# Feed-forward of a transformer layer: the router's matmuls in column groups, expert weights broadcast through DRAM, and rows turned by VectorE and DMA

## The diff under test

The router's matmuls use the weights (32 columns) as the stationary side and write one of four groups of 32 partitions each; tokens of a batch are ordered in 32x32 blocks in `y_raw`. VectorE turns the scores and the weights in 32x32 blocks; the weights go to DRAM and return broadcast over all partitions into `w_b`, three pairs of experts. The selection matmuls and the transposes of the weights on TensorE are gone. From batch 2 on, `rows_cut` turns the rows of a batch in blocks on VectorE, and 16 DMAs regroup them into `y_raw` (`rows_regrouped`); TensorE's `turn` and ScalarE's `take_rows` are left for batches 0 and 1. The router's part of a batch stands behind unit 4, not unit 1. The product with the bias rows is laid out anew, with the same number of matmuls.

```diff
@@ sync: DMAs
+            def weights_out(b):
+                kept = sp.snap(16 * b + 16)
+                sp.wait_ge(route_step, sp.snap(ROUTE_STEPS * b + ROUTE_STEPS))
+                sp.dma_start(w_dram[b], w_t).then_inc(w_stored, 16)
+                sp.wait_ge(w_stored, kept)
+            def weights_in(b, k):
+                rows = w_dram[b].rearrange("(t s) q -> s t q", t=TT)[2 * k:2 * k + 2]
+                for e in range(2):
+                    sp.dma_start(w_b[k][:, e].rearrange("p (t q) -> p t q", t=TT),
+                                 rows[e:e + 1].to_broadcast([P, TT, P])).then_inc(w_loaded[k], 16)
+            def rows_regrouped(b):
+                sp.wait_ge(y_cut, sp.snap(2 * b - 2))
+                sp.wait_ge(y_lo_set, b)
+                for j in range(4):
+                    for i in range(4):
+                        sp.dma_start(y_raw[32 * j:32 * j + 32, :, i * P:(i + 1) * P],
+                                     y_blk[32 * i:32 * i + 32, j]).then_inc(y_in, 16)
+            def rows_out(b):
+                sp.wait_ge(z2_set[TT - 1], sp.snap(b + 2))
+                sp.dma_start(y_res[:].rearrange("p t d -> p (t d)"), x1_dram[b + 1]).then_inc(y_res_loaded, 16)
                 sp.wait_ge(x1_set, sp.snap(b + BATCH + 2))
                 sp.dma_start(out[b], z[:]).then_inc(stored, 16)
+            def weights_ahead(b):
+                nb, made = sp.snap(b + 1), [sp.snap(b * (UNITS // 2) + k + 2) for k in range(2)]
+                weights_out(nb)
+                for k in range(2):
+                    for s in h_set:
+                        sp.wait_ge(s, made[k])
+                    weights_in(nb, k)
+            def ff_batch(b, ahead):
+                rows_regrouped(sp.snap(b + 1))
+                last_weights_in(b)
+                if ahead:
+                    sp.dma_start(y_tok.rearrange("p t d -> p (t d)"), x1_dram[b + 2]).then_inc(y_loaded, 16)
+                rows_out(sp.snap(b - 1))
+                weights_ahead(b)
@@ tensor: route
-                for q in range(TT):
-                    for d in range(DC):
-                        mm = pe.matmul(dst[:, q * P:(q + 1) * P], y_raw[:, d, q * P:(q + 1) * P],
-                                       w_g[:, d], start=(d == 0), stop=(d == DC - 1))
+                for d in range(DC):
+                    rows = y_raw[:, d].rearrange("p (i t c) -> p t i c", i=4, t=TT)
+                    for q in range(TT):
+                        mm = pe.matmul(dst[SLOTS * q:SLOTS * q + SLOTS, 0:P], w_g[:, d], rows[:, q],
+                                       start=(d == 0), stop=(d == DC - 1))
@@ tensor: ff_batch
-                        mm = pe.transpose(bank[4][0:EXPERTS, q * P:(q + 1) * P], w_tok[:, q], ident[:])
...
-                            turn(pe.snap(b + 1))
...
-                            route(pe.snap(b + 1), bank[5])
+                    if u == 4 and more and not first:
                         route(pe.snap(b + 1), bank[5])
...
-                        pe.matmul(bank[4 + e % 2][:], sel[:, e], w_rows, start=True, stop=True)\
-                          .then_inc(widened[e % 2], 1)
@@ scalar
-                act.copy(y_hi[:], y_raw[:]).then_inc(y_hi_set, 1)
+                for d in range(DC):
+                    op = act.copy(y_hi[:, d].rearrange("p (t i c) -> p t i c", t=TT, i=4),
+                                  y_raw[:, d].rearrange("p (i t c) -> p t i c", i=4, t=TT))
+                op.then_inc(y_hi_set, 1)
...
-                    act.copy(w_rows[0:EXPERTS], bank[4][0:EXPERTS, :]).then_inc(w_hi_set, 1)
-                    act.copy(w_rows[64:64 + EXPERTS], bank[4][0:EXPERTS, :]).then_inc(w_hi_set, 1)
+                    act.wait_ge(route_step, act.snap(ROUTE_STEPS * b + ROUTE_STEPS))
+                    act.copy(w_rows, w_t).then_inc(w_rows_set, 1)
...
-                    if u == (3 if first else 1) and more:
+                    if u == (3 if first else 5) and more:
                         odds_of(act.snap(b + 1))
@@ vector
-                dve.tensor_tensor(y_lo[:], y_raw[:], y_hi[:].bitcast(F32), ALU.subtract).then_inc(y_lo_set, 1)
+                for d in range(DC):
+                    tic = "p (t i c) -> p t i c"
+                    op = dve.tensor_tensor(y_lo[:, d].rearrange(tic, t=TT, i=4),
+                                           y_raw[:, d].rearrange("p (i t c) -> p t i c", i=4, t=TT),
+                                           y_hi[:, d].bitcast(F32).rearrange(tic, t=TT, i=4), ALU.subtract)
+                op.then_inc(y_lo_set, 1)
+            def rows_cut(b):
+                dve.wait_ge(y_loaded, dve.snap(16 * b + 16))
...
+                for d in range(DC):
+                    dve.transpose(y_blk[:, :, d].rearrange("p j (t c) -> p t j c", t=TT),
+                                  y_tok[:, :, d * P:(d + 1) * P].rearrange("p t (j c) -> p t j c", j=4)).then_inc(y_cut, 1)
...
+                then(dve.transpose(gate_t.rearrange("p t s -> p (t s)"), src[:, 0:P]))
...
+                then(dve.tensor_copy(w_tok_hi[:], twice[:, :, 0, 0:ROUTED]))
+                then(dve.tensor_tensor(twice[:, :, 2, 0:ROUTED], twice[:, :, 0, 0:ROUTED], w_tok_hi[:].bitcast(F32),
+                                       ALU.subtract))
...
+                then(dve.transpose(w_t, w_tok[:].rearrange("p t s -> p (t s)")))
@@ vector: ff_batch
-                            elif more:
-                                route(dve.snap(b + 1), bank[5])
...
-                    dve.wait_ge(widened[u % 2], at_e[u // 2])
-                    dve.tensor_tensor(hidden[:, u % 2], bank[4 + u % 2][:], hidden[:, u % 2], ALU.mult)\
+                    e = u - SHARED
+                    dve.wait_ge(w_loaded[e // 2], dve.snap(32 * b + 32))
+                    dve.tensor_tensor(hidden[:, u % 2], w_b[e // 2][:, e % 2], hidden[:, u % 2], ALU.mult)\
                        .then_inc(h_set[u % 2], 1)
+                    if u == 4 and more and not first:
+                        route(dve.snap(b + 1), bank[5])
+                    if u == 6 and ahead:
+                        rows_cut(2 if first else dve.snap(b + 2))
```

More of the change, by code:

```diff
@@ L43 @@
 BLOCKS = 4
-ROUTE_STEPS, ROUTE_EXP = 13, 3
+ROUTE_STEPS, ROUTE_EXP = 17, 4
+SLOTS = 32
 SLOT = [2, 0, 1, 2, 0, 1, 2, 0]
@@ L150, in program @@
         b_up = sb("b_up", [P, UNITS])
-        b_down = sb("b_down", [EXPERTS, DIM])
-        sel_raw = view(4096, ROUTED * P).rearrange("p (u m) -> p u m", u=ROUTED)
+        b_down = sb("b_down", [P, DIM])
+        b_part = sb("b_part", [P, 2])
+        w_b = [view(at, 2 * SEQ).rearrange("p (e q) -> p e q", e=2) for at in (4096, 5120, 13312)]
         before = sb("before", [P, EXPERTS * EXPERTS])
+        gate_t = k_rope[:, 0:P].rearrange("p (t s) -> p t s", t=TT)
         gate = sb("gate", [P, TT, EXPERTS])
@@ L227, in program @@
         gated = sems("gated", 2)
-        widened = sems("widened", 2)
         h_set = sems("h_set", 2)
@@ L390, in _ @@
             sp.dma_start(raw_out, t["w_out"]).then_inc(fw_late_loaded, 16)
+            def weights_out(b):
[8 more added lines that the diff above has]
+                                 rows[e:e + 1].to_broadcast([P, TT, P])).then_inc(w_loaded[k], 16)
+            weights_out(0)
+            sp.wait_ge(pv, BATCH * PAIRS + 2)
+            for k in range(3):
+                weights_in(0, k)
             sp.wait_ge(z_set, BATCH + 1)
@@ new lines, in last_weights_in @@
+            def last_weights_in(b):
+                used = sp.snap(sp.snap(b - 1) * (UNITS // 2) + UNITS // 2)
+                for s in h_set:
+                    sp.wait_ge(s, used)
+                weights_in(b, 2)
+            def ff_batch(b, ahead):
[5 more added lines that the diff above has]
+                weights_ahead(b)
@@ L412, in _ @@
+            sp.wait_ge(y_turned, 2)
+            sp.dma_start(y_tok.rearrange("p t d -> p (t d)"), x1_dram[2]).then_inc(y_loaded, 16)
+            weights_ahead(0)
+            with sp.Fori(1, BATCH - 2) as b:
+                ff_batch(b, True)
+            ff_batch(BATCH - 2, False)
+            last_weights_in(BATCH - 1)
+            rows_out(BATCH - 2)
+            sp.wait_ge(x1_set, 2 * BATCH + 1)
+            sp.dma_start(out[BATCH - 1], z[:]).then_inc(stored, 16)
             sp.wait_ge(stored, 16 * BATCH + 16)
@@ L616, in route @@
             def route(b, dst):
-                pe.wait_ge(y_raw_set, pe.snap(b + 1))
-                for q in range(TT):
-                    for d in range(DC):
-                        mm = pe.matmul(dst[:, q * P:(q + 1) * P], y_raw[:, d, q * P:(q + 1) * P],
-                                       w_g[:, d], start=(d == 0), stop=(d == DC - 1))
+                if isinstance(b, int) and b < 2:
+                    pe.wait_ge(y_raw_set, b + 1)
+                else:
+                    pe.wait_ge(y_in, pe.snap(256 * b - 256))
+                for d in range(DC):
[3 more added lines that the diff above has]
+                                       start=(d == 0), stop=(d == DC - 1))
```

(83 more changed lines are left out.)

84 lines of the change are left out of this document (31 added, 53 removed).

## The program it belongs to

```python
x = layernorm(x + attention(x))          # x: 8 batches, 512 tokens, 256 features; 16 heads
x = layernorm(x + ffn(x))

def ffn(xf):                             # 8 gate columns, 6 routed experts, hidden size 128
    gate = xf @ Wg + bg
    vals, ids = top_k(gate, 6)
    probs = softmax(masked to the chosen ids)
    w = probs[:, :6] * routed_mask
    g = einsum('td,ndh->tnh', xf, Wgate) + bgate
    u = einsum('td,ndh->tnh', xf, Wup) + bup
    h = silu(g) * u
    eo = einsum('tnh,nhd->tnd', h, Wdown) + bdown
    routed_out = einsum('tnd,tn->td', eo, w)
    share = silu(xf @ Ws_up + bs_up) @ Ws_down + bs_down
    return routed_out + share
```

## The kernel as it stood

| what | value |
|---|---|
| time, median of 3 runs | 1238.86 us (1236.03 to 1239.19) |
| the profiled execution: its own time / its span | 1235.86 us / 1234.1 us |
| mean granted TensorE clock | 0.984 of full speed |
| busy share of the span: PE, DVE, ACT, POOL | 94%, 81%, 57%, 54% |
| steady feed-forward, 1120 to 1147 us: PE, DVE, ACT, POOL busy of 27.00 us | 27.00, 19.09, 12.19, 11.79 us |
| one 512-column matmul at L640, next one after | starts 976.96 us, next 977.18 us |
| one selection matmul at L729, next one after | starts 977.18 us, next 977.41 us |
| start of L1241 (once a batch) in two successive batches | 968.21 us, 1005.30 us |
| VectorE block transpose, 128x1024 (L1041, attention), mean | 1233 ns |

### One profiled run, no edit

How to read it: one execution, slowest core, us unless ns; L and a number is a source line. 1 busy time by engine, 2 the same in 40 slices (tenths; PEclk the granted TensorE clock), 3 DMA queues, 4 the chain that set the end, 5 groups by cost and what they waited for, 6 DMA issues and landing times.

```text
span 1234.1 us, 18862 instructions
## 1 busy us (share of the span) xinstructions
PE 1157.4 (94%) x5680; PEld 790.6 (64%) x5680; DVE 1004.4 (81%) x1369; ACT 702.1 (57%) x1607; POOL 671.3 (54%) x503
## 2 busy tenths in 40 slices
PE   7899999999999999999999999999949999999995
PEld 4656565566556556655655665565537888888884
DVE  3798999899898989989898998999826766677764
ACT  3566566566656666666666666666624554544451
POOL 2356555665656566565656656565704444444454
PEclk8999999999999999999999999999979999999998
DMA  9378788788878778887887888788870111111011
GB/s 336 74 179 192 172 201 194 183 201 197 209 180 204 192 184 201 201 205 186 200 195 183 200 200 206 188 185 196 210 185 18 52 52 43 42 51 51 17 35 35
DMA packets 109118, 192.35 MB, mean 156 GB/s; under 512 B 30104, under 2 KB 67744, under 8 KB 108576
## 3 DMA queue, kind: packets, MB, share of 16 engines
q1 hardware_dynamic: 106800, 186.00, 61.3%
q10 hardware_dynamic: 2288, 5.99, 1.8%
HBM read 44.06 MB, written 9.44 MB: 43 GB/s over the span
## 4 chain that ended last, share of the span: by engine, by line
PE 41%; SPq 29%; DVE 11%; DMA 7%; issue 6%; ACT 4%; POOL 2%; ACTq 0%; POOLq 0%; DVEq 0%
SPq L332 25%; PE u_bank L488 8%; DMA arena<-arena 5%; PE s_bank L638 4%; DVE arena L1041 4%; PE s_bank L639 4%; PE s_bank L640 4%; PE q_bank L458 3%; PE s_bank L526 3%; PE s_bank L527 2%; PE s_bank L528 2%; DVE neg_max L1094 2%; SPq L339 2%; PE z_bank L657 1%; PE z_bank L655 1%
## 5 line engine op out<-in xcount | busy, mean ns | idle before, releaser
L843 ACT ACTIVATE arena<-s_bank,neg_max 128x512 f32<-128x512 f32 x512 | 347.3, 684 | 201.5 <-DVE neg_max L1094 196.1
L1094 DVE TENSOR_REDUCE neg_max<-s_bank 128x2 f32<-128x1024 f32 x256 | 307.0, 1199 | 45.3 <-PE s_bank L528 44.0
L1041 DVE STREAM_TRANSPOSE arena<-arena 128x1024 f32<-128x1024 f32 x256 | 315.5, 1233 | 4.5 <-DMA arena<-arena 3.9
L1328 POOL TENSOR_TENSOR q_lo<-roped,q_hi 128x512 fp32r<-128x512 f32 x128 | 167.5, 1308 | 194.1 <-ACT q_hi L786 194.1
L488 PE MATMUL u_bank<-arena,v_lat 128*64 128x512 f32 x1024 | 249.6, 609 | 24.0 <-DMA arena<-arena 23.6
L526 PE MATMUL s_bank<-k_split,q_hi 128*128 128x512 f32 x512 | 215.6, 421 | 5.2 <-POOL q_lo L1328 2.7
L528 PE MATMUL s_bank<-k_split,q_lo 128*128 128x512 f32 x512 | 201.7, 394 | 0.0
L527 PE MATMUL s_bank<-k_split,q_hi 128*128 128x512 f32 x512 | 201.4, 393 | 0.0
L1387 POOL TENSOR_TENSOR u_lo<-arena,u_hi 128x512 fp32r<-128x512 f32 x64 | 87.4, 1369 | 165.5 <-ACT u_hi L921 165.5
L488 PEld LDWEIGHTS u_bank<-arena,v_lat 128*64 128x64 f32 x1024 | 62.7, 137 | 146.5 <-issue 110.8
L526 PEld LDWEIGHTS s_bank<-k_split,q_hi 128*128 128x128 f32 x512 | 96.5, 188 | 75.3 <-POOL q_lo L1328 36.3
(11 more groups left out here) (152 smaller groups left out, 2105.3 us busy)
## 6 DMA issues: line engine op xcount, KB each, us to landing
arena<-arena SPq DMA_DIRECT2D x1024, 128.0 KB, 2.4
inv_b<-inv_scratch SPq DMA_DIRECT2D x128, 128.0 KB, 3.4
x_t<-in_xT SPq DMA_DIRECT2D x8, 512.0 KB, 5.3
x_b<-in_x SPq DMA_DIRECT2D x8, 512.0 KB, 5.9
k_split<-k_split ACTq DMA_DIRECT2D x16, 256.0 KB, 4.9
x_scratch<-z SPq DMA_DIRECT2D x8, 512.0 KB, 3.9
x_t<-x_scratch SPq DMA_DIRECT2D x8, 512.0 KB, 3.8
x_b<-x_scratch SPq DMA_DIRECT2D x8, 512.0 KB, 3.2
```

The source lines that it names most:

```text
L843: e = act.activation(probs[:, k % 2, m * SEQ:(m + 1) * SEQ], s_bank[k % 2][:, m], ACT.Exp, bias=neg_max[:, S.buf, j:j + 1], accum_out=sums ...
L1041: dve.transpose(rows[:, k // 2, 8 * (k % 2):8 * (k % 2) + 8], probs[:, k % 2].rearrange("p (a g c) -> p a g c", a=8, g=4)).then_inc(turned ...
L1094: dve.tensor_reduce(neg_max[:, S.buf, 2 * k:2 * k + 2], s_bank[k % 2][:], AX.X, ALU.max, negate=True).then_inc(rowmax[k], 1)
L1328: pool.tensor_tensor(q_lo[:, Q.buf, h], roped[:, h], q_hi[:, Q.buf, h].bitcast(F32), ALU.subtract)\
```

## Forecast, written ahead of the run

TensorE was taken to set the feed-forward time; with VectorE's y_lo the period becomes about 34 us: 3.1 us saved in six batches, about 2 us in first and last, 22 us in all, giving 1217 us, range 1206 to 1230 us.

## Measured

The kernel now needs 2.0% more time.

The changed kernel takes 1264.94 us, the median of 4 runs (1262.21 to 1270.35), against 1239.03 us for the kernel before beside it: ratio 1.0199, 95% interval 1.0168 to 1.0230. It was forecast faster, at 1217 us.

A forecast was written before the change was run, and what follows sets the result against it.

The forecast's parts named there:

- What leaves TensorE: Feed-forward batch: selections, transposes, rows' load wait and router time leave TensorE, saving 3.7 us, or 5.0 us with column-group overlap.
- the period of 37.1 us: Feed-forward stage before the change: a steady batch was taken to last 37.1 us.
- VectorE at about 34 us into a batch: Adding up from unit 4 on, VectorE finishes y_lo about 34 us into a batch, making the period about 34 us.
- the 6.3 us forecast: Router's chain on VectorE, moved from unit 1 to unit 4: 5.05 us, growing by about 1.2 us.
- A bare wait of about 1 us at the batch's start: Next batch's start: without transposes and last selection, TensorE's wait for VectorE's y_lo is bare, about 1 us.
- First batch, about 2 us saved: First feed-forward batch: about 2 us saved through selections and weights' transposes, likewise in the last.
- DMAs off the path: Rows regrouped and weights broadcast by DMA: expected off the path, their data having over 10 us each.
- The slower outcome that was named: Late regrouping issues or weights' round trip, or router holding VectorE longer: over 5 us wait per batch, about 1247 us; slower 0.10.

The follow-up runs named there:

- the first half alone: Changed kernel, but TensorE turns every batch's rows and the router stands behind unit 1; router column groups and weights through DRAM stay: 1271.03 us, ratio 1.0230.

## Review

### Why the prediction was wrong

**The main cause.** Each batch hangs on a loop: TensorE's products, ScalarE's tanh, VectorE's share, and y_lo, the low part of the next batch's rows, without which TensorE cannot start that batch. The change took 3.8 us of work per batch from TensorE, but lengthened VectorE's part of that loop. TensorE's gain turned into two waits (1.57 and 3.0 us), which by themselves made the batch 37.26 us long against 36.46 us before. Behind the longer wait TensorE's clock stood at half (512-column matmuls at 0.43 us in place of 0.23 us), 1.45 us or more on top. Together the batches 2 to 6 went from 36.46 to 38.64 us on the mean.

Three kernels bear this out. With the two waits filled by matmuls on constant data, 4.5 us of added work per batch, the batches fell to 37.71 us, and the kernel took 1255.1 us, about 12 us less than the changed one by ratio (1.0105 against 1.0199); the traces place 6 us of that in the batches 2 to 7. With three steps of 0.46 us left out of the router's chain on VectorE the batches fell to 37.6 us, and the kernel took 1257.4 us (1.0123). With nearly all of the new DMAs left out the steady batch did not move (38.66 us).

A second cause stands beside it: batch 0 grew by 10.3 us. VectorE stood for 10.9 us in it, as the load of batch 2's rows stood in the queue behind the store of batch 7's. With that issue moved ahead batch 0 was 7.0 us shorter, but the next batch grew by 5.7 us, in a wait for the regrouped rows. The kernel then took 1258.4 us (1.0152); its traces show only 1.3 us of that gain in these two batches.

**What leaves TensorE: nearly right.** It was said that 3.7 us a batch would go, 5.0 us if the column groups overlap. They do: at 0.23 us for 512 columns, the router's 16 records of 128 columns would take about 0.9 us one after the other (an estimate), and they hold TensorE for 0.58 us, where they held it for 1.71 us. By the Trainium skill, TensorEngine Tiling (Array Packing), "Key Properties", different tiles can run matmuls in parallel; the trace agrees. The batch whose clock stayed up shows 32.65 us of work against 36.46 us, 3.8 us less. The 5.0 us held 0.7 us of wait for the rows' load, which stood in batch 1 alone, as did the period of 37.1 us; the batches 2 to 6 had no such wait and took 36.46 us. So 4.3 us was the comparable figure.

**VectorE at about 34 us into a batch: the step that failed.** VectorE was to finish y_lo about 34 us into a batch. It ends y_lo 38.5 us into the batch that starts at 1019.05 us. Four terms of that sum were too small:
- TensorE's own way to unit 4 was taken at full clock. The batch starts at half clock, behind the bare wait, and unit 4's tanh ends at 19.0 us; in the kernel before it ended at 20.9 us, and 3.7 us less of TensorE's work gives about 17 us. The clock had no term in the sum: the steady batches of the kernel before had a granted clock of 1.00, with no such wait in them.
- The router's chain took 7.3 us, not the 6.3 us forecast.
- Unit 4's three operations, ahead of the chain, took 3.3 us; at their least durations they take 2.1 us.
- From the chain's end to the end of y_lo it was 8.9 us, where the 34 us leave about 8 us: the two low-row halves took 2.35 us, where one operation had taken 1.22 us.

The last three grew beside GpSimd's work, for which the sum had no term. The product with the weights read one input from PSUM before, at 692 ns on the mean, and now reads both from SBUF, at 992 ns. With GpSimd's work cut to one column in 512 it fell to 692 ns, and a low-row half from 1215 to 687 ns. By the Trainium skill, GPSIMD Engine Reference, "Specifications", GpSimd's SBUF interfaces are shared with VectorE, with contention where VectorE has two SBUF inputs; these numbers agree. The batches fell by 0.9 us in that kernel, with new waits for the regrouped rows in them.

**A bare wait of about 1 us at the batch's start: undersized.** It was 3.0 us, and 1.57 us more in unit 7. A wait was priced as its own length; the half clock behind it came on top.

**First batch, about 2 us saved: the sign was wrong.** The way of the load through an in-order queue was not followed for the one batch in which rows for the batch after next are cut while the attention's last rows are on their way. With the load moved ahead batch 0 was still 3.4 us longer than before the change.

**DMAs off the path: right for the steady batches, not with room.** They were said to have over 10 us. With one of 16 regrouping DMAs and broadcasts to one partition the batches stayed at 38.66 us. But the 16 issues took 13.7 us in the changed kernel, and as soon as something else grew quicker TensorE waited for the regrouped rows, up to 4.9 us.

**The slower outcome that was named.** It had a chance of 0.10: a wait of over 5 us per batch, from DMAs that come late or from the router's new place, and 1247 us. The router's later and longer chain did bring waits, 4.6 us per batch; the late DMAs did not hold the steady batches. The clock and batch 0 made the outcome dearer than the 1247 us.

**What the first half alone would have given.** With the rows turned by TensorE again and the router back behind unit 1 the kernel took 1271.0 us (1.0230), with two waits of 2.1 us and half clock behind both; with those waits filled it took 1250.8 us (1.0076). So the late place of the block transposes is not the whole story: the router's longer chain, 6.3 us there, delayed the next unit's gate in its old place too.

**Open.** Why one regrouping issue takes 0.85 us was not tried, nor what holds the last 3.4 us of batch 0. The 4.0 us before the feed-forward are put down to scatter, from seven other profiled executions, and not to a cause. No kernel was made in which the VectorE part of the loop is as short as before, so the shares of the longer chain and of the operations lengthened beside GpSimd are not told apart.

### What to carry to other kernels

Where one engine is busy all the time and another comes just in time for it, work taken from the first can be worth nothing unless the second's chain to the next hand-over gets shorter too: find the loop that carries one iteration to the next, and add the new work of every engine on it, with durations taken beside the same neighbours. Price a wait that becomes bare on TensorE with the clock behind it; filling it with matmuls of no use can be cheaper than leaving it empty. And when an in-order queue gets a new customer, walk it through the first iteration, where it mixes with the last stage's traffic.

### What the runs showed of the hardware that was not expected

- In the kernel whose rows TensorE turns in every batch, the clock fell to half behind waits of 2.1 us: at the start of a batch and in unit 4 the windows show 0.50 and 0.53. In the changed kernel it stayed up behind the wait of 1.57 us, at 1.00 from 1050 to 1052 us. Behind its waits of 3.0 us it fell in most batches, and not in the one that starts at 1057.76 us; in the kernel with the shorter router chain it stayed up behind one of 3.3 us, at 1019.28 us. So the length of the wait alone did not decide it.
- VectorE operations with two SBUF inputs were lengthened beside GpSimd operations by up to 1.3 us: a 128x256 one from 0.42 to 1.53 us, a 128x512 one from 0.69 to 1.95 us. The end lay up to 0.6 us behind the end of GpSimd's operation.
- Eight router matmuls (16 records of 128 columns) with the 32 weight columns stationary, in four column groups, held TensorE for 0.58 us; with the rows stationary and 128 weight columns moving they held it for 1.71 us.
